# A fused macaron block (half FFN, attention, half FFN): attention issued as one stream of letters

## The edit

The per-quad strings with a lag become one stream of letters, which every engine walks: a head, a step repeated six times, and a last part. The first quad's maxima are merged in two chains: after the first five units, for tokens 0 to 511, and after all 18. The first quad's scores of the first half wait only for the first chain. The 18 units begin after five of the 32 groups of v's projection. The last write of `parts` is split in two, the part that quad 0 reads first. Exponentials go to five slots. Four tiles are turned and projected within the last quad, not one. The last FFN tile is worked on its 96 real rows of 128.

```diff
-RING = 3
+N_PROBS = 5
+EARLY_OUT = 4
-LAG = 6
-ORDER = ("smsmv", "ssomvT", "ssmv", "smsmv", "smvm", "sv", "smsmv", "smvosm", "smv", "smv", "smsmv", "smmsv")
-ORDER_0 = ("mmTmmmmm", "", "", "", "", "", "smsmv", "smsmv", "smmv", "smv", "smsmv", "smsmv")
+HEAD = ("VVVVrVqmmVVVVrmmVVVVVmVVVjVVVVVVTVmmVVmmVmVmVmVVVmmmsmmmjsmmsmTmsmvmmsmvmsmmsmsmsmvvmsmmmv")
+STEP = ("sjmsosvsmmsvTsmsmssmmsmvsmsmvvssmsmvvmsmvvsmsmvvsmmsvo")
+LAST = ("ssvssvjTssosvsssssvvvssvssosvvvvssosasvvsapssapsspssvvvasspvvvo")
+def stream():
+    kinds = {
+        "V": [("project_v", t, dt) for t in range(NT) for dt in range(DT)],
+        "q": [("qk_turn", NT - 1)],
+        "r": [("rest", t) for t in last],
+        "m": [("max", g, k) for g in range(NQ) for k in range(len(UNITS))],
+        "j": [("join", c) for c in range(NQ + 1)],
+        "T": [("maxT", c) for c in range(NQ + 1)],
+        "s": [("score", g, u, i) for g in range(NQ) for u in range(NG) for i in range(n_exps(u) // 2)],
+        "v": [("value", g, u) for g in range(NQ) for u in range(NG)],
+        "o": [("out", g, b) for g in range(NQ) for b in range(2)],
+        "a": [("attn", t) for t in range(EARLY_OUT)],
+        "p": [("project", t) for t in range(EARLY_OUT)],
+    }
...
+def chain(c):
+    if c < 2:
+        return 0, slice(c * HALF, (c + 1) * HALF)
+    return c - 1, slice(0, S)
...
-        probs = place("probs", [P, 3, QH, HALF], F32, B + 48 * KB)
+        probs_of = [place(f"probs{i}", [P, QH, HALF], F32, where + i * 8 * KB)
+                    for i, where in enumerate((B + 48 * KB,) * 3 + (xnT_at - 8 * KB,) * 2)]
...
-                sp.dma_start(qk_scr.rearrange("n c p r t -> r (n c p) t")[:, :, j * 2 * P:(j + 1) * 2 * P],
-                             parts[:, j % 2].bitcast(F32).rearrange("r n c p t -> r (n c p) t")
-                             ).then_inc(parts_out[j % 2], 16)
+                last = j == NT // 2 - 1
+                for n, landed in ((slice(0, 1), quad0_out), (slice(1, DT), parts_out[j % 2])) if last else \
+                        ((slice(0, DT), parts_out[j % 2]),):
+                    sp.dma_start(qk_scr.rearrange("n c p r t -> r n (c p) t")[:, n, :, j * 2 * P:(j + 1) * 2 * P],
+                                 parts[:, j % 2, n].bitcast(F32).rearrange("r n c p t -> r n (c p) t")
+                                 ).then_inc(landed, 16)
...
+            sp.wait_ge(parts_out[0], 16 * NT // 4)
+            sp.wait_ge(quad0_out, 16)
             load_rows(0, slice(HALF, S))
+            move_max(0)
             load_rows(1)
...
             def max_unit(g, k):
+                if k == 0 and g == 0:
+                    pe.wait_ge(rows_early, 16 * n_rows_dma)
+                if k == (0 if g else EARLY):
+                    pe.wait_ge(rows_in[g % SLOTS], 16 * n_rows_dma * (g // SLOTS + 1))
...
             def scores(g, u, i):
-                if u == 0 and i == 0:
-                    pe.wait_ge(max_in[slot], 32 * (g // SLOTS + 1))
+                if (g, u, i) == (0, 0, 0):
+                    pe.wait_ge(max_first, 2 * 16)
+                elif (u, i) == (0 if g else HT, 0):
+                    pe.wait_ge(max_in[slot], 2 * 16 * (g // SLOTS + 1))
...
-            for t in range(1, NT):
+            attn_turn(EARLY_OUT)
+            for t in range(EARLY_OUT, NT):
                 if t + 1 < NT:
                     attn_turn(t + 1)
+                ln_turn(4, t - EARLY_OUT)
                 out_project(t)
-                if 0 <= t - LN_BEHIND < HT:
-                    ln_turn(4, t - LN_BEHIND)
...
             def exps(g, u, i):
-                atleast(act, pv_done, g * NG + (u - 2))
+                if group == 0:
+                    act.wait_ge(part1_done, NT)
+                if group == 3:
+                    act.wait_ge(v_done, NT)
+                if i == 0:
+                    atleast(act, pv_done, group + 1 - N_PROBS)
...
-                step(FT - 1, 0, more=b == 0)
+                step(FT - 1, 0, more=b == 0, rows=F_LAST)
```

More of the change, by code:

```diff
@@ new lines, with letters @@
+HEAD = ("VVVVrVqmmVVVVrmmVVVVVmVVVjVVVVVVTVmmVVmmVmVmVmVVVmmmsmmmjsmmsmTmsmvmmsmvmsmmsmsmsmvvmsmmmv")
+STEP = ("sjmsosvsmmsvTsmsmssmmsmvsmsmvvssmsmvvmsmvvsmsmvvsmmsvo")
+LAST = ("ssvssvjTssosvsssssvvvssvssosvvvvssosasvvsapssapsspssvvvasspvvvo")
+def letters():
+    return HEAD + STEP * (NQ - 2) + LAST
+def stream():
+    last = range(NT - 2, NT)
+    kinds = {
[11 more added lines that the diff above has]
+    }
+    kinds = {letter: iter(things) for letter, things in kinds.items()}
+    order = [next(kinds[letter]) for letter in letters() if letter != " "]
+    assert all(next(things, None) is None for things in kinds.values())
+    return order
@@ L154, in units_of @@
 def units_of(g):
     return UNITS if g else FIRST_UNITS
[L160 to L163, removed]
+RING_FIRST = (0, 1, 2, 3)
+RING = (0, 1, 2, 3, 4, 5, 6)
+RING_LAST = {True: (1, 3, 5, 6), False: (0,)}
 def columns(u):
@@ L187, in fills @@
     table, at, used, read = {}, {}, 0, 0
[L188 to L205, removed]
+    order = stream()
@@ new lines, in fills @@
+    v_end, last_from = order.index(("project_v", NT - 1, DT - 1)), len(order) - sum(c != " " for c in LAST)
+    for place, what in enumerate(order):
+        score = what[0] == "score"
+        if what[0] not in ("score", "max", "maxT", "out"):
+            continue
+        ring = RING_FIRST if place < v_end else RING if place < last_from else RING_LAST[score]
+        first = at.get(ring, 0)
+        at[ring] = first + (2 if score or what[0] == "max" else 1)
+        taken = sorted(ring[i % len(ring)] for i in range(first, at[ring]))
+        free_a, free_b = (max(last[bank][i] for bank in taken) for i in range(2))
+        if score:
+            table[what] = taken, free_a, free_b, read + 1
+            for bank in taken:
+                read += 1
+                last[bank] = 0, read
+        else:
+            used += 1
+            table[what] = taken, free_a, free_b, used
+            for bank in taken:
+                last[bank] = used, 0
@@ L206, in fills, with before @@
     return table
+ORDER = stream()
 FILLS = fills()
-EARLY_FROM = 5
+def chain(c):
+    if c < 2:
+        return 0, slice(c * HALF, (c + 1) * HALF)
+    return c - 1, slice(0, S)
+def before(t, banks):
+    return max((i + 1 for i in range(t) if banks[i] == banks[t]), default=0)
+ATTN_BANK = [2 + (t % 2 if t > EARLY_OUT else 0) for t in range(NT)]
+PROJ_BANK = [4 + (t % 2 if t > EARLY_OUT else 0) for t in range(NT)]
 def macaron_block(nc, x_in, w_ffn, w_qkv, w_out, ln_w, ln_b, ident_in, steps_in, mask_in, floor_in,
@@ L252, in macaron_block @@
         maxp = place("maxp", [P, 2, 2, NT * PLACES], F32)
+        maxv = place("maxv", [P, 2 * NT * 2], F32)
+        max_parts = place("max_parts", [P, 2, PARTS, 2 * NT * 2], F32R)
+        maxT = place("maxT", [PARTS * 2 * NT * 2, P], F32)
         qk_stat = place("qk_stat", [P, 2, 2, 6], F32)
@@ L301, in macaron_block @@
         v_ps = bank[4:6]
+        attnT_ps, proj_ps = [bank[i] for i in ATTN_BANK], [bank[i] for i in PROJ_BANK]
         o_ps = bank[7]
-        proj_ps, attnT_ps = bank[4:6], bank[2:4]
         lnT_ps[4] = [bank[i] for i in (6, 1, 7, 0)]
@@ new lines, in _, with move_max @@
+                for n, landed in ((slice(0, 1), quad0_out), (slice(1, DT), parts_out[j % 2])) if last else \
[3 more added lines that the diff above has]
+                                 ).then_inc(landed, 16)
+            def move_max(c):
+                g, tok = chain(c)
+                sp.wait_ge(ring_a_used, FILLS["maxT", c][3])
+                if c == 2:
+                    sp.wait_ge(max_first, 2 * 16)
+                elif c > 2:
+                    sp.wait_ge(max_in[(c - 3) % SLOTS], 2 * 16 * ((c - 3) // SLOTS + 1))
+                sp.dma_start(max_scr[c % 2].rearrange("p a j t c -> (p a j t) c"), maxT[:, :]).then_inc(max_out, 16)
+                sp.wait_ge(max_out, 16 * (c + 1))
+                for a in range(2):
+                    dst = rows[g % SLOTS][a * RG + ROW_MAX:a * RG + N_ROWS, 0, :, tok].bitcast(F32)
+                    sp.dma_start(dst, max_scr[c % 2, :, a].rearrange("p j t c -> p j (t c)")[:, :, tok]
+                                 ).then_inc(max_in[g % SLOTS] if c else max_first, 16)
@@ L495, in _ @@
+            sp.wait_ge(parts_out[0], 16 * NT // 4)
+            sp.wait_ge(quad0_out, 16)
             load_rows(0, slice(HALF, S))
+            move_max(0)
             load_rows(1)
+            sp.wait_ge(parts_out[1], 16 * NT // 4)
             sp.wait_ge(v_clipped, NT)
[L498 to L503, removed]
+            for g in range(NQ):
+                move_max(g + 1)
+                if g + 2 < NQ:
+                    if g + 2 >= SLOTS:
+                        sp.wait_ge(pv_done, NG * (g + 3 - SLOTS))
+                    load_rows(g + 2)
@@ L571, in ffn, with gate_up @@
                 tok = slice(b * HALF, (b + 1) * HALF)
-                def gate_up(k, parity):
```

(168 more changed lines are left out.)

107 lines of the change are left out of this document (16 added, 91 removed).

## The computation

```python
def ffn(x, W_gate, W_up, W_down):
    return (silu(x @ W_gate.T) * (x @ W_up.T)) @ W_down.T

def attn(x, w_qkv, q_ln_w, q_ln_b, k_ln_w, k_ln_b, w_out):
    q, k, v = split(clip(x @ w_qkv.T, -8, 8), 3)
    q, k = layer_norm(q) * q_ln_w + q_ln_b, layer_norm(k) * k_ln_w + k_ln_b
    scores = einsum("qhd,khd->hqk", heads(q), heads(k)) * 16 ** -0.5
    scores = where(causal, scores + alibi_bias, -inf)
    return einsum("hqk,khd->qhd", softmax(scores), heads(v)).reshape(S, D) @ w_out.T

x = x + 0.5 * ffn(layernorm(x), ...)
x = x + attn(layernorm(x), ...)
x = x + 0.5 * ffn(layernorm(x), ...)
```

## Baseline

| what | us |
|---|---|
| median of 3 runs | 762.83 |
| lowest and highest | 762.75 and 763.78 |
| the profiled execution's own time | 765.62 |
| its span in the profile | 763.8 |
| PE busy | 729.2 (95% of the span) |
| DVE busy | 451.0 (59%) |
| ACT busy | 345.8 (45%) |
| POOL busy | 40.4 (5%) |

### One profiled run, no edit

One profiled execution on the slowest core, in us unless ns is written; L12 is line 12 of the kernel. 1 busy time (PEld: TensorE's weight loads), 2 busy tenths in 40 slices (PEclk: granted clock), 3 DMA queues, 4 the chain that ended last, 5 costly groups with the idle time before them and its releaser, 6 DMA issues.

```text
span 763.8 us, 12118 instructions
## 1 busy us (share of the span) xinstructions
PE 729.2 (95%) x4472; PEld 504.7 (66%) x4472; DVE 451.0 (59%) x627; ACT 345.8 (45%) x637; POOL 40.4 (5%) x73
## 2 busy tenths in 40 slices
PE   4999999999999969899999999998999999999998
PEld 3788887888887845444444444443587888888886
DVE  5734456454678647878788788860277434443343
ACT  3433323443255620266776676777534333333331
POOL 4100001000112120000000000000011000000000
PEclk9999999999999995699999999999999999999999
DMA  8222632223013575415415315001002232232241
GB/s 315 66 101 82 248 123 84 82 85 121 1 56 111 176 253 86 73 24 94 80 20 94 71 27 96 5 3 44 1 2 83 86 120 82 83 117 90 82 137 55
DMA packets 23868, 67.99 MB, mean 89 GB/s; under 512 B 2932, under 2 KB 12148, under 8 KB 23364
## 3 DMA queue, kind: packets, MB, share of 16 engines
q1 hardware_dynamic: 23824, 67.39, 29.9%
HBM read 56.63 MB, written 12.06 MB: 90 GB/s over the span
## 4 chain that ended last, share of the span: by engine, by line
PE 87%; DVE 6%; ACT 3%; DMA 2%; issue 1%; SPq 1%; ACTq 0%; DVEq 0%
PE ring_ps L555 20%; PE ring_ps L557 20%; PE ring_ps L556 20%; PE ring_ps L757 9%; PE ring_ps L732 6%; PE ring_ps L692 6%; DVE maxp L1150 4%; PE ring_ps L741 2%; PE ring_ps L699 2%; ACT probs L935 1%; PE ring_ps L714 1%; PE ring_ps L663 1%; DMA qk_scr<-parts 1%; DMA raw<-w_ffn 1%; PE ring_ps L566 1%
## 5 line engine op out<-in xcount | busy, mean ns | idle before, releaser
L935 ACT ACTIVATE probs<-ring_ps 128x512 f32<-128x512 f32 (+2 forms) x320 | 155.1, 562 | 112.8 <-PE ring_ps L741 97.2
L1150 DVE TENSOR_REDUCE maxp<-ring_ps 128x2 f32<-128x1024 f32 (+5 forms) x163 | 173.0, 1097 | 40.0 <-PE ring_ps L699 19.9
L555 PE MATMUL ring_ps<-xnT_hi,gu_hi 128*128 128x512 f32 x352 | 140.6, 399 | 3.0 <-DVE xnT_lo L987 2.7
L557 PE MATMUL ring_ps<-xnT_hi,gu_lo 128*128 128x512 f32 x352 | 139.9, 398 | 0.0
L556 PE MATMUL ring_ps<-xnT_lo,gu_hi 128*128 128x512 f32 x352 | 139.9, 397 | 0.0
L1028 DVE TENSOR_TENSOR hid<-ring_ps,silu 128x512 f32<-128x512 f32 x44 | 30.4, 691 | 100.5 <-PE ring_ps L557 95.0
L757 PE MATMUL ring_ps<-probs,v_aug 128*32 128x512 f32 (+3 forms) x768 | 83.8, 508 | 3.3 <-ACT oT L915 2.6
L692 PE MATMUL ring_ps<-rows 52*128 52x512 f32 (+3 forms) x384 | 75.8, 435 | 11.3 <-DMA rows<-bias_scr 6.4
L856 ACT ACTIVATE hid_hi<-hid 128x512 fp32r<-128x512 f32 x44 | 27.8, 632 | 129.2 <-DVE hid L1028 129.2
L555 PEld LDWEIGHTS ring_ps<-xnT_hi,gu_hi 128*128 128x128 f32 x352 | 66.8, 190 | 20.2 <-DVE xnT_lo L987 3.1
L557 PEld LDWEIGHTS ring_ps<-xnT_hi,gu_lo 128*128 128x128 f32 x352 | 66.7, 190 | 16.2
(11 more groups left out here) (83 smaller groups left out, 814.0 us busy)
## 6 DMA issues: line engine op xcount, KB each, us to landing
raw<-w_ffn SPq DMA_DIRECT2D x44, 768.0 KB, 4.3
qk_scr<-parts SPq DMA_DIRECT2D x4, 2048.0 KB, 7.3
rows<-qk_scr SPq DMA_DIRECT2D x28, 256.0 KB
rows<-qk_scr SPq DMA_DIRECT2D x36, 128.0 KB
raw_qkv<-w_qkv SPq DMA_DIRECT2D x1, 3072.0 KB, 11.2
x_tok<-x SPq DMA_DIRECT2D x8, 256.0 KB, 5.2
y<-x_tok SPq DMA_DIRECT2D x8, 256.0 KB, 3.6
xn<-w_out SPq DMA_DIRECT2D x1, 1024.0 KB, 4.8
```

Source lines behind the costliest of these rows:

```text
L555: pe.matmul(dst, a_hi, b_hi, start=start, stop=False)
L557: return pe.matmul(dst, a_lo, b_hi, start=False, stop=stop)
L935: act.activation(dst, src, ACT.Exp).then_inc(probs_done, 1)
L1150: ins = dve.reduce_max(dst, src, AX_X)
```

## Forecast, written ahead of the run

TensorE was taken to bound the kernel nearly everywhere, so only lost time around attention's start and end could change: 762.8 - 12 (start) - 4 (end) = 747 us, 8 times in 10 between 738 and 756.

## Timing with the edit

The kernel now needs 1.1% less time.

The changed kernel took 754.46 us (median of 4 runs, 752.67 to 757.12) against 763.22 us of the kernel before (4 runs, 762.75 to 763.78): a ratio of 0.9885, 95% interval 0.9865 to 0.9906, or 8.8 us faster. The profiled execution took 754.33 us, its span 752.6 us.

What follows compares the result with a forecast made beforehand.

Steps and rivals of the forecast that it cites:

- Its amount of work hardly changes: Whole kernel: TensorE's work stays nearly the same, so only lost time around the start and end of attention can change.
- The start of attention: First quad: of 23 us lost, 6.4 waiting for second-half rows and 16.6 to low clock, 12 us come back.
- The strongest way to the other side: First maxima at about 264 us wait for early rows, delaying last split and second load; with last-quad stalls, 766 us.
- The end of attention: Last quad: five slots and three more projections fill gaps of 2.5 us idle and 1.8 of clock, gaining 4 us.
- The middle quads stay as they are: Attention between the first and last quads: no change in time, so no term in the sum.
- The 96 rows shorten no moving columns: Last FFN tile, worked on 96 of 128 rows: no gain, so no term in the sum.

## Afterwards

### Why the prediction was right in direction and wrong in its sum

**The main cause of the 8.8 us is the address of the weights, not the order of the work.** Moving the three small tiles `maxv`, `max_parts` and `maxT` alone, in the old kernel, brought 6.3 us (ratio 0.9917), and 128 unused bytes in place of that move brought 5.6 (0.9927); 256 bytes brought nothing (1.0012). The new order of attention with the weights back at the old addresses brought 3.5 us (0.9954). Matmuls of `xnT` with the weights stood 233.1 ns apart when the two tiles lay at different places within 512 bytes, and 226.7 to 227.1 when they lay at the same.

**"Its amount of work hardly changes", so what can change is lost time at the two ends of attention.** This step failed. The amount of work indeed stayed, but its rate did not: the 88 matmuls in 20 us of a full PE (TensorE) at full clock became 90. Nothing in the sum had a term for it, though the change moves three small tiles, 1152 bytes in each partition, ahead of the weights (in lines that the diff as shown leaves out). By the profiles 4.6 us of the gain lie ahead of attention and 3.2 in the second FFN.

**The start of attention: 12 us predicted, about 3.5 measured.** The prediction took the 6.4 us wait for the second half of the first quad's rows and 16.6 us of low clock, and let about half of the 23 us come back. The wait and the clock were the right places, the size was not. The 3.5 us are what the new order brought alone; the end of attention had no part in them (below). In the 80 us from 252 to 332 the mean granted clock rose from 0.77 to 0.85, so the time lost to it fell from 18.4 to 12.0 us, but PE's idle time did not fall: 10.9 us before (69.11 busy), 11.2 after (68.76 busy). Kernel before, then changed kernel:

```profile
252.00:332.00 80.00, 69.11 (x368) 41.55 (x367) 55.49 (x68) 22.34 (x47) 7.68 (x5) 0.77 0.54 132
...
252.00:332.00 80.00, 68.76 (x428) 41.35 (x426) 62.57 (x77) 26.13 (x51) 6.12 (x3) 0.85 0.52 120
```

The wait of 6.4 us for the second half of the rows went away, as forecast: their last part was issued by 282.2 us, and the forecast had them there at 282 to 284. But counted from the start of attention the issue began no earlier (20.5 us, 20.2 before); the time was owed to the faster stages ahead. And other waits came: 2.6 us for the rows of the first half at 259 us, with the clock at 0.60 from 260 to 268, and 2.8 us for VectorE (1.0 before), whose write of 0.2 us took 3.82 beside GpSimd's split of w_out. Much of the rest is VectorE: it was busy 7.71, 7.75 and 6.40 of three stretches of 8 us from 292 us on, and PE waited for its maxima in pieces of 0.2 to 0.6 us, 4.6 us in all from 210 to 340, and its clock fell again. The prediction named VectorE as the bound, and took too little off for it. Over the whole of attention the profiles differ by 3.4 us (before, then changed):

```profile
257.55:574.77 317.22, 297.61 (x2570) 154.47 (x2569) 220.88 (x280) 182.17 (x374) 9.85 (x11) 0.94 0.30 63
...
252.99:566.79 313.80, 287.90 (x2570) 155.77 (x2569) 222.60 (x283) 182.61 (x374) 9.31 (x11) 0.96 0.31 63
```

The clock gave back some 8 us (about 20 lost to it before, 12 after), and PE's idle time rose by 6, from 19.6 to 25.9 us. How much is due to each wait was not measured.

**The strongest way to the other side** was that the first maxima would come while the early rows are being issued and PE would stand there. That happened, with a wait of 2.6 us, and it did delay the last split of q and k and with it the second load: VectorE's last operation for it began 16.1 us after the start of attention, 4.4 us later than before, which used up what the shorter write saved. Starting the first maxima three projection groups later removed the low clock at 260 us and brought the second load 3.3 us forward, to 270.20 us; that kernel took 750.9 us where the changed one took 754.5, a difference that is not clear of the noise (ratios 0.9844 and 0.9885, intervals that overlap). The wait was given as part of a slow case; it belonged in the sum.

**The end of attention: 4 us predicted, none measured.** In the kernel before, the 50.2 us from the second output of the sixth quad (498.8) on held 5.1 us of idle PE and 1.5 us of clock at a mean of 0.97, and the 25.8 us of projections behind them none: 6.6 in all.

```profile
498.80:549.00 50.20, 45.06 (x428) 19.27 (x425) 14.01 (x25) 37.90 (x80) 0.00 (x0) 0.97 0.05 18
549.00:574.80 25.80, 25.80 (x135) 21.55 (x134) 17.80 (x31) 8.59 (x14) 3.74 (x8) 1.00 0.00 1
```

In the changed kernel the 44.8 us of the last part hold 3.7 us of idle PE, at full clock, and the 22.1 us behind them 3.0: 6.6 in all again. With four tiles already projected, nothing is left to cover the last output, and the waits stand there one behind the other. The waits of PE in the changed kernel from 498 to 575 us show this: 0.7 of the 0.9 us for the output and the 0.8 and 1.4 below it stand between 548 and 553.1 us:

```profile
PE ring_ps L597 <- DVE xn L1028: 1.4, 1, 1.4
PE ring_ps L768 <- ACT oT L961: 0.9, 2, 0.7
PE ring_ps L818 <- DVE attn L1250: 0.8, 1, 0.8
```

The idle time moved from inside the last quad to behind it. The 1.8 us of low clock that the prediction counted there belonged to the one execution and not to the order: the old order with 256 unused bytes or with the small tiles moved shows a clock of 1.00 over the same stretch, and the new order at the old addresses shows 0.97.

**The middle quads stay as they are.** Right: from the second output of the first quad to that of the sixth it took 144.2 us before (354.58 to 498.79) and 144.4 after (355.52 to 499.90). PE's idle time in them rose from 3.0 to 6.9 us with the same 1449 matmuls, and they grew no longer. Five slots for the exponentials made no visible difference to the time there; they were not tried alone.

**"The 96 rows shorten no moving columns."** The two spans of the second FFN agree: 185.8 us with 96 rows (changed kernel) and 185.5 without them (tiles moved alone).

So the time fell within the forecast range by luck: a predicted 16 us from attention were 3.5, and 5 to 6 us came from something that the prediction had not seen. Without it the changed order takes 761.1 us, outside the range of 738 to 756.

### What to carry to other kernels

A diff that moves an allocation is two changes. Before crediting the new order, compare stages that the order doesn't touch: a count of matmuls in equal windows of a full engine at full clock (88 against 90 here) shows it at once. Then try a few paddings ahead of large operands, which cost one line each; here 128 bytes in the old kernel (ratio 0.9927) brought at least as much as the whole new order of attention did (0.9954).

Work brought forward starts where its data is ready, not where its slot is free: the early maxima came ahead of their rows, and PE stood 2.6 us for them; the kernel that started them later had the lowest median of all. And work pulled out of a tail into an earlier gap takes away the cover of the waits that stay in the tail.

### What was not expected of the hardware

- The distance from one 128x512 float32r matmul to the next depends on where the stationary and moving operand lie in a partition, 233.1 ns against 226.7 with PE full and the clock at 1.00. Fast: weights 128 past a multiple of 512 bytes with `xnT` 128 past one (three kernels: the old one with 128 bytes added, the old one with 1152, and the changed one). Slow: weights at 0 (two kernels) or 256 past it (one). The weight loads last 186 to 190 ns in all of them. Down matmuls, whose two operands both lie in region A, stood 228 ns apart in the slow placements, at 0 and 256 alike, and 227 in the fast one, which speaks for the relative and not the absolute place. The output projections, whose two operands also lie at equal places in every kernel, stood 228 to 231 ns apart by the median, in the slow kernels as in the fast, so equal places may not be all that it takes. Moving `xnT` instead of the weights wasn't tried, nor other distances, so the period of 512 and the cause in the chip stay open.
- A VectorE write of 128x64 elements took 3.82 us beside a GpSimd operation of 4.55 us and 0.18 without it, while VectorE's reductions out of PSUM of 1.2 us went on beside the same GpSimd operation in the kernel before (four in 4.75 us from 276.60 us on, the last three of them beside GpSimd's 4.53 us from 277.88).
- After a wait of 2.6 us for rows the granted clock was 0.60 over the next 8 us, at half speed in a part of them; with a start that shortened that wait to 0.8 us it was 1.00 in the same stretch.
